# Attention scores through three shared two-bank PSUM slots, with the first pass's groups ahead of the second's and the logarithm in two parts

## The chip, the cores and the metric

One core of one Trainium2 chip runs the whole program in one launch. The metric is device microseconds of that launch. PE is TensorE (PEld its weight loads), DVE VectorE, ACT ScalarE, POOL GpSimd, SP the engine that issues most DMAs.

## The reference

A block of three layers on x of shape (4, 512, 128): half a mixture-of-experts layer (8 experts, top 1), attention with 16 heads of 8 channels, half a mixture-of-experts layer again, each on a layer norm of x. The change lies in the attention:

```python
L = einsum('bhqd,bhkd->bhqk', q, k) * scale
L_y = einsum('bhqd,bhkd->bhqk', q, k_y) * scale
agg = sum(exp(clip(L_y, -15, 15)) * mask, -1, keepdims=True) + EPS
r = log(abs(L) + EPS) - log(agg + EPS)
w = softplus(r) * mask
A = w / (sum(w, -1, keepdims=True) + EPS)
out = einsum('bhqk,bhkd->bhqd', A, v)
```

The mask is causal. So every head of every batch needs two score matrices of 512 x 512, lower triangle: L_y for agg, and L for the weights.

## The kernel before

The two expert layers (`ffn(0)`, `ffn(1)`) stand before and after the attention. The attention is written out by hand, engine by engine, as one loop of `END_STEP` steps `s` that each engine's program repeats in its own order; nothing is scheduled by a tool, and engines meet only in semaphores. A step of the first pass handles one pair of heads (`par` 0 and 1) of one batch, 32 steps in all; a step `v = s - LAG` of the second pass does the same 12 steps later, when agg of that batch is known and has been multiplied into q. So steps 0 to 11 hold the first pass alone, 12 to 31 both, 32 to 43 (`v` from `TAIL` = 20) the second alone.

*First pass.* `scores_a` (L1234): PE multiplies queries by keys y, four query tiles `i` of 128 rows against 128, 256, 384 or 512 keys, both heads at once in two row halves of the array, into bank pairs 0-1 and 2-3 in turn. `clip_scores` (L976, instruction L984): DVE clips and masks the tile, both heads in one instruction, into `CL[i]`. `first_pass` (L726, L732): ACT takes the exponential head by head with a running sum (each an ACTIVATE and an accumulator read); eight a step.

*Second pass.* `scores_b` (L1246, matmuls L1269): PE multiplies keys by scaled queries, transposed (keys in partitions). The lower triangle of a head is cut into three groups of 512, 512 and 256 columns (`SEG_J`), and group k of six is one head's (`par = k % 2`), in banks 4 and 5 in turn. `abs_scores` (L989, L1007): DVE ands off sign and masked elements, one instruction per head and group, into a buffer `weights(v)`. `second_pass` (L737, L741): ACT takes ln(1 + x) of the 2560 columns of both heads in one instruction. `weigh` (L1275, L1291): PE multiplies the weights of two steps (four heads in four column strips) by v, in fp32, in four pieces of 512, 384, 128 and 256 columns, which add up in bank 6. `av_out` (L744, L750) copies the sum on ACT; `weighed_t` (L1297, L1307) transposes it on PE into the bank of group 4; `heads_out` (L1011, L1017) copies it on DVE. `v_prefix` (L1311, L1319) makes prefix sums of v once a batch, in bank 7.

PE's order in a step is the table that matters: groups a0 b0 a1 b1 a2 b2 a3 b3 b4 b5, each b a single head's, with weighing pieces placed after numbered groups (`PIECES`). The waits that hold a bank are

```python
if a >= 2:
    pe.wait_ge(s_cl, a - 1)
...
elif c >= 2:
    pe.wait_ge(s_abs, c - 1)
```

From `TAIL` on another scheme holds: banks `TAIL_BANKS`, other weight buffers (`head_weights`), two sums in turn in banks 6 and 3 (`av_bank`), the heads leaving four steps late (`leaving`), and the last two batches' finishing one step later (`late`).

Beside these, steps 0 to 6 carry the second half of the projections: `project` (PE), `first_term` (ACT, L682), `remainder` (DVE, L951), `second_term` (ACT, L689: a bf16 copy of the remainder) and POOL's third term (L523). At the end `layer_norm(4)` (DVE: small operations, then twelve normalisations L813; PE: transposes L1108; ACT: copies), `gate`, `ranks` and `route(1, 0)` of the second expert layer are interleaved with the last steps (`LN_EARLY`, `TURN_EARLY`), and `normalise` (POOL, L591 and L593) and the projection back finish the last batch.

## Time and profile before

| what | us |
|---|---|
| median of 3 runs (lowest, highest) | 549.42 (549.25, 553.76) |
| the profiled execution's own time | 549.42 |
| its span, first to last instruction | 547.5 |
| busy in the span: PE, DVE, ACT, POOL | 371.3, 320.7, 293.0, 157.0 |
| mean granted TensorE clock | 0.769 |

The span is cut below where the stages of the attention begin: 149.6 (first score matmul), 201.4 (first clip of step 12), 356.1 (the first pass is done), 425.9 (end of the last mask) and 446.7 (start of the layer norm of the last batch). Busy times of one engine are unions: overlapping instructions count once. The granted clock is a share of 2.4 GHz; TensorE runs at 1.2 or 2.4 GHz, so 0.69 is a mean of the two levels.

### The profile page before, as it was taken

Reading aid. Unit: us, or ns where it says so; the run is one execution under the profiler, and the core shown is the slowest. Engines: PE = TensorE matmul, PEld = TensorE weight load, DVE = VectorE, ACT = ScalarE, POOL = GpSimd, SP = SyncE. Lnnn points to the kernel's source line nnn. Section 1 sums busy time; section 2 is a strip of 40 time slices with the busy share of each in tenths; the row PEclk is TensorE's granted clock in tenths of the full one; section 3 lists DMA queues with packets and bytes.
Section 4 is the critical chain, followed back from the end, with each engine's and each line's share of the span. In section 5 each row is a group of like instructions: output and inputs, shape, how many; then the busy total and the mean of one; then the engine's idle time right before and its main releaser. Section 6 shows DMA issues by size and latency. Waiting matters only on the chain.

```text
span 547.5 us, 8402 instructions
## 1 busy us (share of the span) xinstructions
PE 371.3 (68%) x2302; PEld 210.0 (38%) x2302; DVE 320.7 (59%) x789; ACT 293.0 (54%) x811; POOL 157.0 (29%) x248
## 2 busy tenths in 40 slices
PE   2602999816476357879787897887787571099990
PEld 2501999712332011223222332332332361089980
DVE  6630122165488899998988878865885455012113
ACT  2200445504399999987988677733663320035550
POOL 5474444403102340032001401014010047354441
PEclk9999999957787555778777575765986865579996
DMA  7035455226988930011000200002000042545535
GB/s 253 26 112 151 134 148 147 68 83 131 211 172 186 213 86 0 2 39 39 2 1 1 77 1 1 1 0 78 0 2 1 0 172 76 160 132 153 145 93 166
DMA packets 35332, 47.41 MB, mean 87 GB/s; under 512 B 4750, under 2 KB 21142, under 8 KB 35036
## 3 DMA queue, kind: packets, MB, share of 16 engines
q1 hardware_dynamic: 28380, 36.63, 26.3%
q0 software_dynamic: 3456, 7.12, 4.2%
q10 hardware_dynamic: 3456, 3.17, 2.1%
q8 instruction: 20, 0.33, 0.3%
q14 instruction: 20, 0.16, 0.1%
HBM read 22.88 MB, written 7.24 MB: 55 GB/s over the span
## 4 chain that ended last, share of the span: by engine, by line
PE 45%; DVE 23%; ACT 11%; issue 10%; DMA 5%; ACTq 5%; SPq 0%; DVEq 0%; POOL 0%; POOLq 0%
PE PS L1169 9%; PE PS L1291 9%; PE PS L1153 8%; DVE R L1007 7%; PE PS L1269 6%; ACT R L732 4%; DVE R L984 3%; PE PS L1319 3%; ACT CL L732 2%; DVE CL L984 2%; PE PS L1241 2%; DMA R<-R 2%; DVE R L813 2%; DVE X L931 2%; DVE R L794 2%
## 5 line engine op out<-in xcount | busy, mean ns | idle before, releaser
L1007 DVE TENSOR_TENSOR R<-PS,MB 128x512 int32<-128x512 int32 x183 | 104.0, 593 | 24.1 <-PE PS L1269 23.8
L741 ACT ACTIVATE R<-R 128x2560 f32<-128x2560 f32 (+1 forms) x32 | 71.6, 2236 | 27.0 <-DVE R L1007 26.9
L643 ACT ACTIVATE R<-PS,R 128x128 f32<-128x128 f32 x184 | 52.4, 368 | 56.7 <-PE PS L1153 39.6
L732 ACT ACTIVATE R<-R 128x128 f32<-128x128 f32 (+2 forms) x192 | 77.3, 409 | 9.0 <-DVE R L984 8.8
L1269 PE MATMUL PS<-QPS,R 64*128 64x512 bf16 (+3 forms) x256 | 68.0, 374 | 19.9 <-DVE R L1007 13.8
L984 DVE SCALAR_TENSOR_TENSOR R<-PS,MA 128x256 f32<-128x256 f32 (+2 forms) x96 | 64.4, 682 | 18.2 <-PE PS L1241 16.0
L1241 PE MATMUL PS<-R 64*128 64x128 bf16 (+3 forms) x256 | 52.6, 389 | 31.0 <-DVE R L984 19.5
L1291 PE MATMUL PS<-R,V 128*32 128x512 f32 (+3 forms) x488 | 63.9, 600 | 1.8 <-ACT QT L741 1.2
L513 POOL DMA_INDIRECT y_d<-R,dest x46 | 44.2, 961 | 54.7 <-DVE R L897 52.9
L1169 PE MATMUL PS<-R 128*128 x368 | 54.0, 290 | 0.0
L897 DVE COPY R<-PS 128x128 f32 (+1 forms) x46 | 13.4, 292 | 68.1 <-PE PS L1169 55.1
L1153 PE MATMUL PS<-R 128*128 128x128 f32 x368 | 51.9, 289 | 1.7 <-DVE R L889 1.7
L1269 PEld LDWEIGHTS PS<-QPS,R 64*128 64x128 bf16 x256 | 18.4, 100 | 89.4 <-DVE R L1007 74.8
L1153 PEld LDWEIGHTS PS<-R 128*128 128x128 f32 x368 | 47.9, 204 | 2.5 <-DVE R L889 2.5
L1169 PEld LDWEIGHTS PS<-R 128*128 128x128 f32 x368 | 45.2, 193 | 3.2
L732 ACT ACTIVATE CL<-CL 128x512 f32<-128x512 f32 x64 | 39.8, 625 | 7.3 <-DVE CL L984 7.0
L1142 PE MATMUL PS<-ident,R 128*128 128x128 f32 x46 | 8.9, 325 | 51.2 <-DMA R<-xs_d 51.2
L889 DVE COPY R<-PS (+2 forms) x12 | 8.0, 669 | 57.2 <-PE PS L1142 55.6
L984 DVE SCALAR_TENSOR_TENSOR CL<-PS,MA 128x1024 f32<-128x1024 f32 x32 | 38.9, 1217 | 1.3 <-ACT CL L732 1.3
L502 POOL DMA_INDIRECT xs_d<-R x32 | 31.2, 974 | 27.8 <-DVE R L850 19.0
L1241 PEld LDWEIGHTS PS<-R 64*128 64x128 bf16 x256 | 12.8, 99 | 68.0 <-DVE R L984 45.3
L732 ACT ACTIVATION_READ_ACCUMULATOR R<-R 128x1 f32 x192 | 37.0, 193 | 0.0
(156 smaller groups left out, 483.7 us busy)
## 6 DMA issues: line engine op xcount, KB each, us to landing
R<-w SPq DMA_DIRECT2D x38, 258.0 KB
R<-R SPq DMA_DIRECT2D x32, 256.0 KB, 7.4
R<-w SPq DMA_DIRECT2D x2, 2048.0 KB
R<-QPS SPq DMA_DIRECT2D x16, 256.0 KB, 4.4
QPS<-R SPq DMA_DIRECT2D x32, 128.0 KB, 2.4
R<-w ACTq DMA_DIRECT2D x8, 258.0 KB
R<-y_d SPq DMA_DIRECT2D x8, 256.0 KB, 3.6
R<-xs_d POOLq DMA_DIRECT2D x30, 64.5 KB, 2.6
```

The costliest lines, as they stand in the source:

```text
L502: pool.indirect_dma_start(xs_d, bass.IndirectOffsetOnAxis(posx[:, n:n + 1], 0), XN1_ROWS[:, n, :], None).then_inc(s_sct, 16)
L513: pool.indirect_dma_start(y_d, bass.IndirectOffsetOnAxis(dest[:, s:s + 1], 0), YO[:, s, :], None).then_inc(s_yd, 16)
L643: last = act.activation(HT[:, k % 2, c * P:(c + 1) * P], PS[:, k % 2, c * P:(c + 1) * P], ACT.Gelu, bias=W1[:, k, F + c:F + c + 1])
L732: act.activation(CL[i][:, par, 0:n], CL[i][:, par, 0:n], ACT.Exp, scale=SCALE, accum_out=aggf[:, ds(s + (2 * i + par) * STEPS, 1)])\
L741: last = act.activation(w, w, ACT.Ln, bias=1.0, scale=1.0)
L984: dve.scalar_tensor_tensor(out=CL[i][:, :, 0:n], in0=PS[:, bank:bank + 2, 0:n], scalar=-CLIP, in1=spread(MA[:, SEQ - n:SEQ].rearrange("p ( ...
L1007: dve.tensor_tensor(head_weights(v, par)[:, at:at + n].bitcast(i32), PS[:, bank, 0:n].bitcast(i32), MB[:, SEG_MASK[g]:SEG_MASK[g] + n], AL ...
L1153: last = pe.matmul(PS[:, s % 2, c * P:(c + 1) * P], W1[:, s % RING, c * P:(c + 1) * P], XT[:, s // 4 % 2, (s % 4) * P:(s % 4 + 1) * P], st ...
L1169: last = pe.matmul(PS[:, 6 + s % 2, 0:P], HT[:, s % 2, c * P:(c + 1) * P], W2[:, ds(e * F + c * P, P)], start=False, stop=c == FC - 1)
L1241: last = pe.matmul(PS[:, 2 * (i % 2) + par, 0:n], QS[rows, hp, (b * TB + i) * P:(b * TB + i + 1) * P], YS[rows, hp, b * SEQ:b * SEQ + n], ...
L1269: last = pe.matmul(PS[:, b_bank(k, alone), at:at + n], KS[rows, hp, (b * TB + j) * P:(b * TB + j + 1) * P], QPS[rows, b % 2, hp, j * P:SEQ ...
L1291: last = pe.matmul(PS[quad:quad + QUAD, av_bank(v), j * P:SEQ], VF[:, head:head + QUAD], head_weights(u, par)[:, J_OFF[j]:J_OFF[j] + SEQ - ...
```

## The change

One numbering of score groups for both passes: group n of the program goes to slot `slot(n)`, two banks each (0-1, 2-3, 4-5); only the first two are used for the first 21 groups, while the projections still need banks 4 and 5. A group holds both heads of a pair side by side in the two banks. The first pass has three groups a step (tile 3; tiles 2 and 0; tile 1), the second pass three (as before, but two heads together), so six in a step with both, in the order a0 b0 a1 b1 a2 b2. A group is filled when DVE has read the one three (at first two) before it, counted by one semaphore `s_read`. The weighing pieces stand behind a0, b0 and a1. The logarithm comes in two parts: columns 0 to 511 of both heads after b0's mask, the rest after b2's. The separate scheme from `TAIL` on goes, and so do `late` and the fourth weight buffer. The second terms of the second projection half move from ACT to POOL. `layer_norm(4)` moves from step 43 to step 45 on DVE (behind the last batch's denominators), its transposes behind the projection back, and the first routing part behind the loop.

```diff
+Y_TILES = (((3, 0),), ((2, 0), (0, 384)), ((1, 0),))
+Y_N = (512, 512, 256)
+SLOTS = (slice(0, 2), slice(2, 4), slice(4, 6))
+TWO_SLOTS = 7
+AV_BANK = 6
-LN_EARLY = (NB - 1) * HP + LAG - 1 + HP
-TURN_EARLY = (NB - 1) * HP + N_AT + 1
+LN_EARLY = (NB - 1) * HP + N_AT
+TURN_EARLY = (NB - 1) * HP + P_AT
...
+    return v - 3 if v % 2 == 1 and 0 <= v - 3 < STEPS else None
+def fills_before(s):
+    return 3 * min(s, STEPS) + 3 * max(0, min(s - LAG, STEPS))
+def a_fill(s, g):
+    return fills_before(s) + (2 * g if s >= LAG else g)
+def b_fill(v, g):
+    return fills_before(v + LAG) + (2 * g + 1 if v + LAG < STEPS else g)
+def slot(n):
+    return n % 2 if n < 3 * TWO_SLOTS else (3 * TWO_SLOTS + 2 - n) % 3
+def ao_fill(v):
+    return b_fill(v, 2) if v < STEPS else fills_before(v + LAG)
+HEADS_IN = {ao_fill(v): leaving(v) + 2 for v in range(STEPS + 3) if leaving(v) is not None}
...
+            for at in (SEQ - P, SEQ):
+                pool.affine_select(out=MA[:, at:at + P], in_=MA[:, at:at + P], compare_op=ALU.is_ge,
...
+                    if m >= 6:
+                        pool.wait_ge(s_rem, m + 1)
+                        pool.tensor_copy(SP3[u][:, 1, c * SEQ:(c + 1) * SEQ], REM[:, c, :]).then_inc(s_mid, 1)
...
-                if 1 <= s < 7:
-                    second_term(5 + s)
...
+            def logs(v, part):
+                act.wait_ge(s_read, b_fill(v, (0, 2)[part]) + 1)
+                w = weights(v)[:, :, (0, SEQ)[part]:(SEQ, HEAD_W)[part]]
+                act.activation(w, w, ACT.Ln, bias=1.0, scale=1.0).then_inc(s_ln, 1)
...
+                if 1 <= v <= STEPS:
+                    logs(v - 1, 1)
+                if s <= STEPS and leaving(v) is not None:
+                    av_out(leaving(v))
                 if s < STEPS:
-                    first_pass(s, range(TB))
+                    exponentials(s, 0)
                 if 0 <= v < STEPS:
-                    second_pass(v)
+                    logs(v, 0)
+                if s < STEPS:
+                    exponentials(s, 1)
+                    exponentials(s, 2)
...
+            def clip_scores(s, g):
+                n = Y_N[g]
+                dve.wait_ge(s_pa, 6 * s + 2 * (g + 1))
+                if s:
+                    dve.wait_ge(s_e, 8 * (s - 1) + Y_EXPS[g])
...
+                    out=CL[g][:, :, :], in0=PS[:, SLOTS[slot(a_fill(s, g))], 0:n], scalar=-CLIP,
+                    in1=spread(mask, 1, 2), op0=ALU.max, op1=ALU.min).then_inc(s_read, 1)
...
+                dve.tensor_tensor(
+                    weights(v)[:, :, at:at + n].bitcast(i32),
+                    PS[:, SLOTS[slot(b_fill(v, g))], 0:n].bitcast(i32),
+                    spread(mask, 1, 2), ALU.bitwise_and).then_inc(s_read, 1)
...
+            def slot_free(n):
+                if n == 3 * TWO_SLOTS:
+                    pe.wait_ge(s_hi, 12)
+                    pe.wait_ge(s_rem, 12)
+                elif n >= 2:
+                    pe.wait_ge(s_read, n - (1 if n < 3 * TWO_SLOTS else 2))
+                    if n - 3 in HEADS_IN:
+                        pe.wait_ge(s_ao, HEADS_IN[n - 3])
...
+                pe.wait_ge(s_ln, 2 * v + (3 if piece == 0 else 4))
+                if piece == 0 and v:
+                    pe.wait_ge(s_aot, v // 2)
...
+                for g in range(3):
+                    if s < STEPS:
+                        scores_a(s, g)
+                    if s < STEPS and g == 0 and leaving(v) is not None:
+                        weigh(leaving(v), 2)
+                    if s < STEPS and g < 2 and leaving(v + 1) is not None:
+                        weigh(leaving(v + 1), g)
+                    if g == 2 and leaving(v) is not None:
+                        weighed_t(leaving(v))
                     if 0 <= v < STEPS:
-                        scores_b(v, k, s >= STEPS)
+                        scores_b(v, g)
+                    if s < STEPS and g == 0 and leaving(v) is not None:
+                        weigh(leaving(v), 3)
+                    if s >= STEPS and g == 0 and leaving(v) is not None:
+                        weigh(leaving(v), 2)
+                        weigh(leaving(v), 3)
+                    if s >= STEPS and g != 1 and leaving(v + 1) is not None:
+                        weigh(leaving(v + 1), g // 2)
```

What this moves is shown in three places. The first is PE in a step with both passes in which weighing begins. Before (L1241 a first-pass group, L1269 a second-pass group, L1291 a weighing piece), from the step's last first-pass group on:

```order
L1241 MATMUL PS<-R 128x512 x2
L1269 MATMUL PS<-QPS,R 128x128
L1269 MATMUL PS<-QPS,R 128x384
L1291 MATMUL PS<-R,V 32x512 x4
L1269 MATMUL PS<-QPS,R 128x256
L1291 MATMUL PS<-R,V 32x384 x4
L1269 MATMUL PS<-QPS,R 128x256
L1291 MATMUL PS<-R,V 32x128 x4
```

Now (L1253 first pass, L1268 second pass, L1286 weighing), the whole step:

```order
L1253 MATMUL PS<-R 128x512 x2
L1286 MATMUL PS<-R,V 32x512 x4
L1268 MATMUL PS<-QPS,R 128x512 x2
L1253 MATMUL PS<-R 128x384 x2
L1253 MATMUL PS<-R 128x128 x2
L1286 MATMUL PS<-R,V 32x384 x4
L1268 MATMUL PS<-QPS,R 128x128 x2
L1268 MATMUL PS<-QPS,R 128x384 x2
L1253 MATMUL PS<-R 128x256 x2
L1268 MATMUL PS<-QPS,R 128x256 x2
```

The pieces have moved from between the small single-head groups at the end of a step to behind the large two-head groups at its start.

The second place is DVE in one step with both passes. Before (L984 a clip, L1007 a mask):

```order
L984 SCALAR_TENSOR_TENSOR R<-PS,MA 128x256 [waits exp_summed,ly_ready]
L1007 TENSOR_TENSOR R<-PS,MB 128x512 [waits av_done,l_ready]
L984 SCALAR_TENSOR_TENSOR R<-PS,MA 128x512 [waits exp_summed,ly_ready]
L1007 TENSOR_TENSOR R<-PS,MB 128x512 [waits l_ready]
L984 SCALAR_TENSOR_TENSOR R<-PS,MA 128x768 [waits exp_summed,ly_ready]
L1007 TENSOR_TENSOR R<-PS,MB 128x512 [waits av_done,l_ready]
L984 SCALAR_TENSOR_TENSOR CL<-PS,MA 128x1024 [waits exp_summed,ly_ready]
L1007 TENSOR_TENSOR R<-PS,MB 128x512 [waits l_ready]
L1007 TENSOR_TENSOR R<-PS,MB 128x256 [waits av_done,l_ready]
L1007 TENSOR_TENSOR R<-PS,MB 128x256 [waits l_ready]
```

Now (L993 a clip, L1008 a mask):

```order
L993 SCALAR_TENSOR_TENSOR CL<-PS,MA 128x1024 [waits exp_summed,ly_ready]
L1008 TENSOR_TENSOR R<-PS,MB 128x2x512 [waits av_done,l_ready]
L993 SCALAR_TENSOR_TENSOR R<-PS,MA 128x1024 [waits exp_summed,ly_ready]
L1008 TENSOR_TENSOR R<-PS,MB 128x2x512 [waits av_done,l_ready]
L993 SCALAR_TENSOR_TENSOR R<-PS,MA 128x512 [waits exp_summed,ly_ready]
L1008 TENSOR_TENSOR R<-PS,MB 128x2x256 [waits av_done,l_ready]
```

Ten instructions over 5120 elements a partition have become six over the same 5120, the largest first.

The third place is PE in the last stretch, where a pair of steps' heads are transposed. Before (L1307 the transposes):

```order
L1269 MATMUL PS<-QPS,R 128x128
L1269 MATMUL PS<-QPS,R 128x384
L1307 MATMUL PS<-ident,R 128x36 x4
L1269 MATMUL PS<-QPS,R 128x256 x2
L1269 MATMUL PS<-QPS,R 128x512 x2
```

Now (L1299 the transposes):

```order
L1268 MATMUL PS<-QPS,R 128x128 x2
L1268 MATMUL PS<-QPS,R 128x384 x2
L1299 MATMUL PS<-ident,R 128x36 x4
L1268 MATMUL PS<-QPS,R 128x256 x2
L1268 MATMUL PS<-QPS,R 128x512 x2
L1286 MATMUL PS<-R,V 32x512 x4
```

The order around the transposes is the same; what differs is the wait in front of the next step's 512-wide group, which before was for DVE's copy of these heads and now is for the group three before it.

## Rows read from the trace of the kernel before

**Rows 1.** Busy us of each engine (x instructions), PEclk, DMA share, GB/s, five stretches

```profile
149.60:201.40 51.80, 30.91 (x133) 11.10 (x134) 44.33 (x65) 50.23 (x204) 15.11 (x26) 0.66 0.83 177
201.40:356.10 154.70, 125.64 (x724) 41.91 (x721) 135.59 (x239) 127.61 (x357) 22.21 (x49) 0.69 0.05 15
356.10:425.90 69.80, 56.28 (x364) 21.88 (x363) 48.03 (x107) 31.11 (x20) 11.53 (x26) 0.73 0.06 16
425.90:446.70 20.80, 14.02 (x108) 11.40 (x100) 9.83 (x45) 7.39 (x10) 3.75 (x6) 0.79 0.11 30
446.70:547.50 100.80, 59.27 (x455) 53.24 (x455) 26.47 (x102) 29.89 (x97) 44.56 (x53) 0.75 0.49 143
```

**Rows 2.** Waits, second stretch (201.4 to 356.1): us in total, times, longest

```profile
PEld PS L1269 <- DVE R L1007: 55.8, 73, 1.7
...
ACT R L741 <- DVE R L1007: 11.2, 18, 1.1
...
DVE R L1007 <- PE PS L1269: 9.2, 12, 1.1
...
DVE R L984 <- PE PS L1241: 9.2, 10, 2.7
```

**Rows 3.** Waits, third stretch (356.1 to 425.9)

```profile
DVE R L1007 <- PE PS L1269: 14.6, 13, 2.1
...
DVE QT L1007 <- PE PS L1269: 6.8, 6, 1.9
...
PE PS L1269 <- DVE R L1017: 3.5, 3, 1.2
```

**Rows 4.** Timeline of PE and DVE, one step: start us, us, engine line operation

```profile
276.25 1.93 PE L1291 MATMUL PS<-R,V 128*32 128x512 f32 x8
...
278.12 0.39 PE L1269 MATMUL PS<-QPS,R 64*128 64x256 bf16 x1
...
278.44 1.51 PE L1291 MATMUL PS<-R,V 128*32 128x384 f32 x8
...
280.30 0.42 DVE L1007 TENSOR_TENSOR R<-PS,MB 128x256 int32<-128x256 int32 x1 [1.12 <-PE PS L1269]
```

**Rows 5.** Groups by shape, DVE, second stretch: busy us, mean ns | idle before

```profile
L1007 DVE TENSOR_TENSOR R<-PS,MB 128x512 int32<-128x512 int32 x80 | 54.5, 682 | 0.1
...
L984 DVE SCALAR_TENSOR_TENSOR CL<-PS,MA 128x1024 f32<-128x1024 f32 x20 | 24.3, 1215 | 0.0
...
L1007 DVE TENSOR_TENSOR R<-PS,MB 128x256 int32<-128x256 int32 x40 | 16.7, 418 | 9.3 <-PE PS L1269 9.2
...
L984 DVE SCALAR_TENSOR_TENSOR R<-PS,MA 128x256 f32<-128x256 f32 x20 | 8.2, 408 | 4.8 <-PE PS L1241 4.7
```

**Rows 6.** Timeline of DVE, two masks back to back

```profile
239.63 1.01 DVE L1007 TENSOR_TENSOR R<-PS,MB 128x512 int32<-128x512 int32 x2
```

**Rows 7.** Timeline of ACT, a second term and the instruction behind it; a halved logarithm

```profile
160.05 0.62 ACT L689 ACTIVATE QPS<-R 128x512 bf16<-128x512 f32 x1
...
160.57 0.37 ACT L694 ACTIVATE QT<-PS 128x256 f32<-128x256 f32 x1
...
402.09 1.26 ACT L741 ACTIVATE R<-R 128x1280 f32<-128x1280 f32 x1
...
403.25 1.26 ACT L741 ACTIVATE QT<-QT 128x1280 f32<-128x1280 f32 x1
```

**Rows 8.** Timeline of ACT, DVE and PE, after the last mask

```profile
431.74 0.60 ACT L750 ACTIVATE R<-PS 128x512 f32<-128x512 f32 x1 [0.96 <-PE PS L1291]
...
434.98 0.36 DVE L1017 COPY R<-PS 128x72 f32<-128x72 f32 x2
...
435.49 1.89 PE L1307 MATMUL PS<-ident,R 128*128 128x36 f32 x8 [3.82 <-DVE R L1017]
```

**Rows 9.** Busy us of each engine as in rows 1, two single steps

```profile
201.40:207.65 6.25, 3.95 (x19) 0.83 (x15) 6.09 (x10) 5.20 (x22) 0.00 (x0) 0.50 0.00 0
...
331.70:341.12 9.42, 6.71 (x36) 3.02 (x35) 8.14 (x16) 7.79 (x19) 1.20 (x1) 0.50 0.00 1
```

More of the change, by code:

```diff
@@ L1092, in _ @@
                     layer_norm(4, XN1)
+            route(1, 0)
             layer_norm(5, XN1)
@@ L1266, in scores_b @@
+            def scores_b(v, g):
+                b, hp, n = v // HP, v % HP, b_fill(v, g)
+                slot_free(n)
                 at = 0
                 for j in SEG_J[g]:
-                    n = SEQ - j * P
-                    last = pe.matmul(PS[:, b_bank(k, alone), at:at + n],
-                                     KS[rows, hp, (b * TB + j) * P:(b * TB + j + 1) * P],
-                                     QPS[rows, b % 2, hp, j * P:SEQ], start=True, stop=True)
-                    at += n
@@ L1273, in scores_b @@
-                last.then_inc(s_pb, 1)
+                    w = SEQ - j * P
+                    for par in range(2):
+                        rows = slice(64 * par, 64 * par + KROWS)
+                        last = pe.matmul(PS[:, SLOTS[slot(n)], :][:, par, at:at + w],
+                                         KS[rows, hp, (b * TB + j) * P:(b * TB + j + 1) * P],
+                                         QPS[rows, b % 2, hp, j * P:SEQ], start=True, stop=True)
+                        if j == SEG_J[g][-1]:
+                            last.then_inc(s_pb, 1)
```

227 lines of the change are left out of this document (71 added, 156 removed).

## Prediction

> **What bounds the kernel now.** I read the busy time of the engines by stage first, then who waited for whom in each stage, then the durations, and last the timeline of single steps. Attention runs from 149.6 to 446.7 us, in four stretches; the two feed-forward parts around it are not touched, and the last 100.8 us are taken as unchanged [rows 1]. In the first stretch (12 steps of the first pass alone, 51.80 us) ACT is busy for 50.23 us: it is the bound. In the second (20 steps with both passes, 154.70 us, 7.7 us a step) DVE has 135.59 us of work, PE 125.64 at a granted clock of 0.69, ACT 127.61: three nearly equal loads, so the waits between them count. DVE's idle time there is 154.70 - 135.59 = 19.1 us, and 9.2 + 9.2 us of it is waiting for PE's score matmuls; PE in turn waits for DVE to free banks, ACT 11.2 us for the last mask [rows 2]. In the third stretch (12 steps of the second pass alone, 69.80 us) DVE has 48.03 us of work and waits 14.6 + 6.8 us for PE [rows 1, 3]. PE is busy for 56.28 us.
>
> Why DVE waits for PE is seen in one step [rows 4]. At 276.25 PE starts the 512-wide weighing piece (1.93 us); the next mask group's matmul begins at 278.12, the next piece (1.51 us) follows, and DVE, which had been left one clip and two masks, stands idle for 1.12 us before 280.30. The score groups are small and the pieces stand between single heads' groups.
>
> **Part by part.** *Fewer, larger DVE reads.* Masks of both heads become one instruction (six to three a step), four clips become three; the elements stay. Two masks back to back, 682 and 418 ns long, take 1.01 us together, so neighbours overlap by 90 ns [rows 5, 6]. From 682 ns (512 wide) to 1215 ns (1024 wide) is 533 ns for 512 elements, so the fixed part is 682 - 533 = 149 ns, of which 149 - 90, about 60 ns, are paid per instruction. Four fewer per step: 0.24 us x 20 steps = 4.9 us in the second stretch; three fewer in the third: 0.18 x 12 = 2.2 us. In the first stretch it is hidden under ACT. The Trainium skill (VectorE: DVE Perf Modes, "The TRN2 errata — SBUF-src ops pay a fixed extra latency per instruction") charges a PSUM read 120 cycles beside its elements, an estimate of 0.125 us each at 0.96 GHz. By that the two terms would be 10 and 4.5 us, and the forecast some 7 us lower; the overlap in the rows halves the charge, and I go by the rows.
>
> *Second term moved.* The six bf16 copies of the second projection half leave ACT for POOL. One takes 0.62 us and the next instruction starts 0.52 us after it [rows 7], so 6 x 0.52 = 3.1 us go from the stretch in which ACT is the bound. POOL is busy for only 15.11 of 51.80 us there [rows 1], which hides its copies (behind them in its queue stand the third terms, then the sums of agg, which wait for ACT's step 7 anyway); without that cover they would delay the stacks by as much. Against it, the first group is now the 1024-wide one: ACT's first exponential waits for a clip of 1215 ns instead of 408 [rows 5], +0.8. Sum -2.3; bounds -3.9 (the DVE saving counts too) and +1.
>
> *Logarithm in two parts.* Two parts of 1280 columns already occur: 1.26 us each, 1.16 apart [rows 7], 2.32 us for the pair. I have no row for the same gap after a whole one; by the 0.10 overlap of these two, a split costs ACT 0.1 us a step, 2 us in the second stretch. It lies beside DVE's work as long as ACT has idle time (27 us there [rows 1]). In return the part that a weighing waits for is done earlier.
>
> *Shared slots and PE's order.* All score groups now rotate through three slots of two banks. A group may be filled when DVE has read the third group before it, so two groups are always ahead, up to 2.3 us of DVE work, and a weighing piece is issued behind a first-pass group instead of between single heads. Walk through two steps, PE at 1.2 GHz. Behind the 512-wide piece DVE has two 512-element groups (about 0.6 us each) and one of 1024 (1.13): 2.3 us; the piece takes 1.9 and the next group about 0.65 until DVE can read it, 0.3 uncovered. The 384-wide piece waits for the second log part, which ACT ends some 1.7 us after the last mask; then 1.5 + 0.65, against three groups of 1024 (3.4): 0.5 uncovered. The eight transposes (1.89 us [rows 8]) and their group against 1.13 + 0.6: 0.6 uncovered. Together 1.4 us per two steps at 1.2 GHz; at 2.4 GHz the durations halve and nothing is uncovered. A mean clock of 0.69 means 1.2 GHz for (1 - 0.69) / 0.5 = 62% of the time: 0.9 us per two steps, 8 us over nine pairs. Four steps' worth of prefix matmuls, the steps in which ACT is the longer engine, and the start I put at 5 us more. So 13 of the 19.1 us idle stay: -6. Bounds: none goes (0), or all but 2 go (-17). The stretch: -4.9 - 6 = -11.
>
> *The last twelve steps.* Before, the first group of a step waits for the copy of transposed heads made just ahead of it, since it shares the bank (the 3.5 us line of [rows 3]); now that wait comes three groups later. The special order at stage change (other weight buffers, one more step of lag) goes as well. I take 6.5 of the 21.4 us of DVE idle as gone, plus the 2.2 of fewer instructions: -8.7; bounds +3 (the old five-bank scheme had more room) and -18.
>
> *The end.* Before, the copy of heads at 434.98 is queued behind the layer norm's twelve normalisations on DVE, and the last transposes, whose operand ACT copied at 431.74 to 432.34, start only at 435.49 [rows 8]: 3.1 us. Now the layer norm follows the copy and lies beside POOL's normalising and the projection. The last weighing waits for a 1536-wide log part instead of a whole one: about -1.0. Given back: the layer norm's transposes and the first routing part stand behind the projection, +1.3. Sum -2.8; bounds -5 and +2. No DMA is issued by what moves; SP's load of the second layer's weights waits for the last projection, which comes no later.
>
> *At no cost:* one more mask fill on POOL at the start, beside x's normalising.
>
> **Sum.** -2.3 - 11 - 8.7 - 2.8 = -24.8. The profiled execution took 549.42 us, 1.92 more than its span of 547.5, and is the median run itself: 549.4 - 24.8 = 524.6 us.
>
> **Rivals.**
> 1. *Stalls only move (547 us).* ACT becomes the bound: 127.6 + 2 us of work in the second stretch against 130.7 for DVE. For it: the two are that close. Against: both lie 24 us below the stretch's 154.7. What DVE saves would return as idle time, and only ACT's 2.3 us would remain.
> 2. *The shared ring exposes the weighing (568 us, slower).* One in-order ring serves both passes, so each uncovered piece holds both. If PE stays at 1.2 GHz and each pair of steps exposes 1.93 + 1.51 + 1.89 us, that is 2.67 us of idle a step: 130.7 + 18 x 2.67 = 178.7, +24 in the second stretch; with no gain in the third, -2.3 + 24 - 2.8 = +19. It decides from 1.6 us of idle a step, if the third gains nothing: 130.7 + 18 x 1.6 = 159.5 makes up for the other terms. For it: a step at 0.50 took 9.42 us with 8.14 of DVE work. Against: another at 0.50, without weighing, ran at 6.25 with 6.09 [rows 9], and the order leaves two groups ahead. The Trainium skill (TensorE: Matmul & The Clock Gate, "A second HAM failure mode: psum-queue depth-cycling") says that cycling through PSUM banks lets TensorE idle briefly and its clock swing; the 0.69 here fits that already, and if the new ring lowers it, this rival's mechanism has its clock.
> 3. *PE at 1.2 GHz throughout, pieces covered as walked (534 us).* The 1.4 us come in all pairs (+5 on my term) and the third stretch gains about 4 us less.
> 4. *Idle time vanishes (505 us).* PE at 2.4 GHz: second stretch 133, third 52, so -2.3 - 22 - 18 - 2.8 = -45.
>
> **How the numbers follow.** Forecast 0.52, rival 1 0.14, rival 2 0.09, rival 3 0.12, rival 4 0.13. The forecast's own range is 512 to 537. Rivals 3 and most of 4 and half of 1 are taken in: 505 to 546. About 1% (5.5 us) is what a measurement can tell. Faster by over 1%: 0.52 + 0.12 + 0.13 and a little of rival 1 = 0.79; slower by over 1%: 0.09 and a little more, 0.10; within 1%: 0.11.
>
> **What would show it.** Right: the first stretch ends near 199 us with ACT still full; masks of 2x512 take about 1.2 us; DVE's idle time in the second stretch falls from 19 to about 13 us and the stretch to some 144; the third falls to about 61; the copy of the last heads no longer stands behind the normalisations. Wrong: second-stretch DVE idle at 19 or more with waits for PE's groups behind weighing pieces, a granted clock below 0.6, ACT gapless, or a third stretch of 70 us.

## The result, and the profile after

The changed kernel takes 513.84 us (median of 12 runs, 505.94 to 516.25), the kernel before 552.86 us beside it (12 runs, 549.01 to 555.99). The ratio is 0.9248, 95% interval 0.9199 to 0.9297: faster. The ratios here and below are of the fast runs alone, those within 1.5% of the fastest of the same kernel (5 of these 12, the profiled one not among them), and so not the quotients of the medians. The profiled execution took 515.24 us with a span of 513.6, against 549.42 and 547.5: 33.9 us less span, where the prediction had 24.8.

Busy time of each engine by stretch, as in [rows 1] (span, then PE, PEld, DVE, ACT, POOL with instructions, PEclk, DMA share, GB/s); the stretches end at the same events as those of before, but the first starts here at the first clip, and in [rows 1] at the first score matmul, which stands at 148.90 here:

```profile
149.60:200.50 50.90, 29.99 (x130) 11.73 (x128) 42.60 (x53) 46.36 (x194) 18.79 (x32) 0.67 0.84 178
200.50:338.40 137.90, 99.94 (x723) 40.57 (x720) 127.56 (x159) 127.38 (x379) 22.35 (x48) 0.78 0.06 16
338.40:391.30 52.90, 45.04 (x373) 19.12 (x371) 44.30 (x71) 33.66 (x33) 11.84 (x26) 0.88 0.08 21
391.30:409.10 17.80, 11.61 (x86) 8.93 (x85) 10.65 (x45) 5.97 (x8) 2.66 (x5) 0.81 0.29 102
409.10:513.60 104.50, 60.43 (x464) 54.47 (x463) 26.74 (x103) 29.87 (x97) 45.82 (x54) 0.76 0.47 126
```

Against [rows 1] the second, third and fourth are shorter by 16.8, 16.9 and 3.0 us, and the last is longer by 3.7. The first is 51.6 us from its first score matmul, 0.2 shorter; attention also starts 0.7 us earlier. In the second, DVE's work fell by 8.0 us to 127.56 and its idle time from 19.1 to 10.3. In the third the work fell by 3.7 and the idle time from 21.8 to 8.6: there the change gave most beyond the forecast. PE's mean granted clock rose from 0.69 to 0.78 and from 0.73 to 0.88.

DVE's mask and clip groups by shape in the second stretch, as in [rows 5] (count | busy us, mean ns | idle before them, who ended most of it):

```profile
L1008 DVE TENSOR_TENSOR R<-PS,MB 128x1024 int32<-128x1024 int32 x40 | 48.7, 1216 | 3.2 <-PE PS L1268 3.0
...
L993 DVE SCALAR_TENSOR_TENSOR CL<-PS,MA 128x1024 f32<-128x1024 f32 x20 | 24.1, 1206 | 2.7 <-PE PS L1253 2.6
L1008 DVE TENSOR_TENSOR R<-PS,MB 128x512 int32<-128x512 int32 x20 | 13.7, 685 | 4.9 <-PE PS L1268 4.9
```

A mask of both heads takes 1216 ns, as was forecast; DVE still waits a little ahead of masks. Its wait for PE there (us in total, times, longest), to set beside [rows 2]:

```profile
DVE R L1008 <- PE PS L1268: 7.9, 12, 0.9
```

DVE's 9.2 + 9.2 us of waiting for PE have become 7.9 for masks, 0.9 at most each, and 2.6 for clips. A timeline of PE and DVE, first the transposes of one pair of steps, then those of a later pair with the 512-wide weighing piece that follows (start us, us, engine, line, operation, idle time before it):

```profile
250.77 1.05 PE L1299 MATMUL PS<-ident,R 128*128 128x36 f32 x8 [0.38 <-DVE R L993]
...
294.73 1.89 PE L1299 MATMUL PS<-ident,R 128*128 128x36 f32 x8 [0.82 <-DVE R L993]
...
297.01 0.69 DVE L1008 TENSOR_TENSOR R<-PS,MB 128x512 int32<-128x512 int32 x1 [0.71 <-PE PS L1268]
...
298.46 1.94 PE L1286 MATMUL PS<-R,V 128*32 128x512 f32 x8
...
300.79 1.23 DVE L1008 TENSOR_TENSOR R<-PS,MB 128x1024 int32<-128x1024 int32 x1 [0.21 <-PE PS L1268]
```

The eight transposes at 294.73 take 1.89 us, and DVE waits 0.71 us for the group behind them, near the 0.6 of the prediction's walk. It goes with the clock: in seven of the nine pairs of steps the transposes run at a granted clock of 0.50, take 1.89 or 1.90 us, and DVE waits 0.70 or 0.71 us for that group, 4.9 us in all; in the other two (at 250.77 and 309.01) they run at 1.00, take 1.05 us, and DVE does not wait there. The 512-wide weighing piece (1.94 us at 298.46) leaves 0.21 us uncovered, but two instructions of a batch's finishing (0.69 us each) stand ahead of DVE's clip in this step; over the stretch the masks of 1024 elements wait 3.0 us for PE, up to 0.9 at a time. Before, a piece had left 1.12.

In the first stretch the waits show what the prediction did not expect:

```profile
DVE CL L993 <- PE PS L1253: 9.9, 5, 4.0
...
ACT CL L739 <- DVE CL L993: 5.4, 4, 2.2
```

ACT is busy for 46.36 of 50.90 us and waits for clips, which wait for PE's first score group of a step. The longest of DVE's waits, 4.0 us, ends where the stretch begins, so 5.8 of the 9.9 us lie inside it.

### The profile page after: what moved, and what is told of

Same layout as the page of the kernel before. It is cut to its first block, busy times and chain, and to the rows that moved or that the text cites. A ratio compares the mean times of both kernels' runs of the same rounds, so it can differ in the third digit from the quotient of the medians.

```text
span 513.6 us, 8259 instructions
## 1 busy us (share of the span) xinstructions
PE 332.3 (65%) x2302; PEld 204.8 (40%) x2302; DVE 308.4 (60%) x661; ACT 289.9 (56%) x834; POOL 161.8 (32%) x255
## 4 chain that ended last, share of the span: by engine, by line
PE 42%; DVE 20%; issue 15%; ACT 9%; DMA 6%; ACTq 5%; POOL 2%; SPq 0%; DVEq 0%; POOLq 0%
PE PS L1171 10%; PE PS L1155 9%; PE PS L1286 5%; DVE R L993 5%; DVE R L1008 5%; ACT R L739 4%; PE PS L1299 4%; PE PS L1268 3%; ACT CL L739 2%; DMA R<-R 2%; DVE CL L993 2%; PE PS L1210 2%; DVE X L940 2%; DVE R L803 2%; PE PS L1168 1%
## 5 line engine op out<-in xcount | busy, mean ns | idle before, releaser
L1008 DVE TENSOR_TENSOR R<-PS,MB 128x1024 int32<-128x1024 int32 (+1 forms) x96 | 98.4, 1038 | 16.1 <-PE PS L1268 15.7
L747 ACT ACTIVATE R<-R 128x1024 f32<-128x1024 f32 x64 | 80.2, 1263 | 13.5 <-DVE R L1008 13.2
L739 ACT ACTIVATE R<-R 128x384 f32<-128x384 f32 (+2 forms) x192 | 77.1, 407 | 0.6
L1253 PE MATMUL PS<-R 64*128 64x512 bf16 (+3 forms) x256 | 40.4, 372 | 34.5 <-DVE R L1008 14.1
L993 DVE SCALAR_TENSOR_TENSOR R<-PS,MA 128x1024 f32<-128x1024 f32 x64 | 59.7, 949 | 0.8 <-ACT R L739 0.8
L1286 PE MATMUL PS<-R,V 128*32 128x256 f32 (+3 forms) x512 | 56.7, 531 | 3.7 <-ACT R L747 3.7
L906 DVE COPY R<-PS 128x128 f32 (+1 forms) x46 | 13.4, 292 | 69.1 <-PE PS L1171 55.9
L1268 PE MATMUL PS<-QPS,R 64*128 64x512 bf16 (+3 forms) x256 | 37.0, 338 | 16.1 <-DVE CL L993 8.3
L993 DVE SCALAR_TENSOR_TENSOR CL<-PS,MA 128x1024 f32<-128x1024 f32 x32 | 38.7, 1210 | 12.5 <-PE PS L1253 12.4
L1253 PEld LDWEIGHTS PS<-R 64*128 64x128 bf16 x256 | 12.0, 103 | 63.9 <-DVE R L1008 25.5
L1268 PEld LDWEIGHTS PS<-QPS,R 64*128 64x128 bf16 x256 | 9.9, 96 | 61.0 <-issue 19.7
```

What stands on the lines that cost most here:

```text
L739: act.activation(e, e, ACT.Exp, scale=SCALE, accum_out=aggf[:, ds(s + (2 * i + par) * STEPS, 1)])\
L747: act.activation(w, w, ACT.Ln, bias=1.0, scale=1.0).then_inc(s_ln, 1)
L993: dve.scalar_tensor_tensor(out=CL[g][:, :, :], in0=PS[:, SLOTS[slot(a_fill(s, g))], 0:n], scalar=-CLIP, in1=spread(mask, 1, 2), op0=ALU.ma ...
L1008: dve.tensor_tensor(weights(v)[:, :, at:at + n].bitcast(i32), PS[:, SLOTS[slot(b_fill(v, g))], 0:n].bitcast(i32), spread(mask, 1, 2), ALU. ...
L1253: last = pe.matmul(PS[:, SLOTS[slot(n)], :][:, par, at:at + (i + 1) * P], QS[rows, hp, (b * TB + i) * P:(b * TB + i + 1) * P], YS[rows, hp ...
L1268: last = pe.matmul(PS[:, SLOTS[slot(n)], :][:, par, at:at + w], KS[rows, hp, (b * TB + j) * P:(b * TB + j + 1) * P], QPS[rows, b % 2, hp, ...
```

## Experiments

The theory: three slots let PE stand two groups ahead of DVE, and this covers the weighing. The rivals: the order of the pieces, the number of DVE instructions, the split logarithm, or the clock. Each time below is a median with its ratio to the kernel before, measured beside it. Dots in the code mark what is left out. Each run's windows have the columns of the first table.

**Only two slots.** `slot(n)` stays at n % 2.

```diff
-TWO_SLOTS = 7
+TWO_SLOTS = 10 ** 6
...
-                    if n - 3 in HEADS_IN:
-                        pe.wait_ge(s_ao, HEADS_IN[n - 3])
+                    if n - 2 in HEADS_IN:
+                        pe.wait_ge(s_ao, HEADS_IN[n - 2])
```

> The changed kernel with its score groups rotating through two slots of two banks to the end instead of three from step 7 on. Theory (the third slot lets PE stand two groups ahead, and this covers the weighing pieces and transposes): DVE's idle time in the stretch of both passes goes back from 10 to 19 us or more and in the last twelve steps from 9 to 15 us or more, so 528 to 545 us. Rival A (order and fewer instructions do it, the slot is not needed): within 3 us of 514. Rival B (the third stretch's gain is the special tail order's removal alone): only the stretch of both passes grows, the third stays at 53 us. The first stretch, which has two slots either way, stays at 51 us by all.

533.1 us, ratio 0.9699 (0.9611 to 0.9787). Its second and third stretch:

```profile
199.20:351.40 152.20, 108.43 (x723) 41.35 (x722) 128.75 (x159) 129.74 (x381) 22.85 (x50) 0.72 0.05 15
351.40:409.60 58.20, 49.62 (x373) 21.22 (x372) 44.69 (x71) 33.09 (x31) 11.17 (x24) 0.80 0.07 19
```

DVE's idle time is 152.20 - 128.75 = 23.5 and 13.5 us, where the changed kernel has 10.3 and 8.6. The theory holds: without the third slot the two stretches are 14.3 and 5.3 us longer. The idle time of the third stretch rises to 13.5, below the 15 that was expected: of the 16.9 us won there the slot is only a part.

**One logarithm a step.**

```diff
-                act.wait_ge(s_read, b_fill(v, (0, 2)[part]) + 1)
-                w = weights(v)[:, :, (0, SEQ)[part]:(SEQ, HEAD_W)[part]]
-                act.activation(w, w, ACT.Ln, bias=1.0, scale=1.0).then_inc(s_ln, 1)
+                if part == 0:
+                    return
+                act.wait_ge(s_read, b_fill(v, 2) + 1)
+                w = weights(v)[:, :, 0:HEAD_W]
+                act.activation(w, w, ACT.Ln, bias=1.0, scale=1.0).then_inc(s_ln, 2)
...
-                pe.wait_ge(s_ln, 2 * v + (3 if piece == 0 else 4))
+                pe.wait_ge(s_ln, 2 * v + 4)
```

> The changed kernel with the logarithm of a step as one instruction of 2x1280 behind the last mask, in the place of its second part. Theory (the split lets a weighing start before the last mask's log and shortens the end): ACT saves 0.1 us a step, about 2 us of its 127, but PE's first pieces wait longer, +1 to +5 us in the stretch of both passes, +2 to +5 in the last twelve steps and about +1 at the end: 518 to 525 us. Rival A (the split only costs ACT, whose 127 us are now as long as DVE's): 511 to 513 us. Rival B (the split decides the third stretch): third stretch above 62 us.

558.55 us, ratio 1.0144 (1.0049 to 1.0239): the whole gain is gone, and the time is far above the 518 to 525 us of the theory.

```profile
200.80:362.50 161.70, 107.02 (x726) 38.85 (x722) 127.92 (x159) 123.70 (x355) 22.32 (x48) 0.70 0.05 14
362.50:434.50 72.00, 52.56 (x370) 19.52 (x368) 44.76 (x72) 32.56 (x26) 11.81 (x26) 0.74 0.06 15
```

```profile
DVE R L1010 <- PE PS L1270: 31.9, 12, 4.2
PEld PS L1288 <- ACT R L749: 28.3, 9, 3.8
```

The waits are those of the second stretch (us in total, times, longest). PE stops 9 times, 3 us each, at a weighing piece (L1288) for the log (L749); the score groups behind that piece come late, and DVE waits 31.9 us. The third stretch alone grew by 19.1 us, so rival B is right there, and the second by 23.8. Whether the split itself or the early place of the pieces asks for it was open, hence the next two.

**One logarithm, later pieces; then the split put back.** Both runs put pieces 0 and 1 behind the middle second-pass group of the even step and 2 and 3 behind the first of the odd step. In steps with both passes:

```diff
-                    if s < STEPS and g == 0 and leaving(v) is not None:
-                        weigh(leaving(v), 2)
-                    if s < STEPS and g < 2 and leaving(v + 1) is not None:
-                        weigh(leaving(v + 1), g)
...
                     if s < STEPS and g == 0 and leaving(v) is not None:
+                        weigh(leaving(v), 2)
                         weigh(leaving(v), 3)
+                    if s < STEPS and g == 1 and leaving(v + 1) is not None:
+                        weigh(leaving(v + 1), 0)
+                        weigh(leaving(v + 1), 1)
```

In the last steps the condition `s >= STEPS and g != 1` with one piece becomes `s >= STEPS and g == 1` with both. The first run has the whole log besides.

> As the run with one logarithm (558.6 us), but with the weighing pieces behind second-pass groups by twos: pieces 0 and 1 behind the middle group of the even step in all steps, 2 and 3 behind the first group of the odd step. So no piece stands in PE's queue ahead of the log that feeds it. Theory A (the split was needed only because the pieces stand early: with a whole log PE stops at the first piece until DVE's last mask and 2.3 us of log are over, with the two filled slots run dry): back to 510 to 518 us, the stretch of both passes 134 to 139 us, the last twelve steps 55 to 60. Theory B (the split itself is the gain: a 2.3 us block of ACT holds the exponentials and through them DVE's clips): above 530 us, the stretch of both passes over 150. Half-way, 518 to 530: both.

531.69 us, ratio 0.9612 (0.9535 to 0.9688). Second and third stretch and the end:

```profile
200.80:339.10 138.30, 97.33 (x724) 38.07 (x721) 127.08 (x159) 123.01 (x355) 22.26 (x48) 0.76 0.06 16
339.10:404.40 65.30, 47.99 (x372) 20.45 (x371) 44.34 (x71) 32.53 (x26) 11.77 (x26) 0.80 0.06 17
404.40:425.90 21.50, 13.39 (x82) 9.80 (x81) 10.66 (x45) 6.82 (x8) 2.66 (x5) 0.62 0.27 96
```

The second stretch is back at 138.30 with a whole log: there theory A is right, the split is needed only because the pieces stand early. The third stays at 65.30 and the end at 21.50, so the total stands above theory A's 510 to 518. ACT's work in the second fell to 123.01 us without shortening it.

> The run with one logarithm and late pieces (531.7 us, last twelve steps 73.7 us) with the logarithm in two parts again; pieces 0 and 1 stand behind the middle group of the even step in all steps. Theory A (in the last twelve steps, which have no exponentials, the split itself is the gain: the first part is done before the last mask, so the pieces wait for 1.5 us of log and not 2.3, and ACT's copy of the weighed heads does not hold the whole log): last twelve steps 55 to 60 us, 509 to 515 us. Theory B (the late, paired place of the pieces costs the time there): last twelve steps above 68 us, 520 us or more.

509.41 us, ratio 0.9245 (0.9179 to 0.931):

```profile
199.20:333.80 134.60, 97.10 (x726) 39.56 (x722) 127.12 (x159) 125.29 (x374) 22.31 (x48) 0.77 0.06 17
333.80:384.40 50.60, 42.64 (x369) 18.76 (x368) 44.03 (x71) 34.36 (x39) 11.83 (x26) 0.90 0.08 22
384.40:401.60 17.20, 11.01 (x85) 8.32 (x84) 10.59 (x44) 5.96 (x8) 2.66 (x5) 0.80 0.26 92
```

Theory A: with nothing changed but the split, the third stretch falls by 14.7 us to 50.60 and the end by 4.3. (The expectation's 73.7 us for the last twelve steps is counted from another mark than the 65.30.) The second stretch falls by 3.7 as well, but profiles of the same attention code differ by 3.1 there (last section). The waits of the third stretch show how: with the whole log PE's weight loads for the pieces (L1288) wait 13.4 us for the log, ACT waits 21.7 us for the weighed sum, whose copy stands ahead of the next log, and DVE waits 20.3 us for score groups; with the split these are 6.7, 5.5 and 5.9 us. That these steps have no first-pass group which could cover a wait for the log is the likely reason why the second stretch does not need the split; it is argued, not shown.

**Pieces by twos** with the split log, in the steps with both passes only (the diff above without its last-steps part).

> The changed kernel with the four weighing pieces of a pair of steps issued by twos behind a second-pass group (pieces 0 and 1 behind the middle group of the even step, 2 and 3 behind the first group of the odd step) instead of one by one behind first-pass groups; only the steps with both passes are changed. Theory (one piece at a time is covered by the two groups that stand ahead, two in a row are not: 1.93 + 1.51 us at 1.2 GHz against 2.3 us of DVE work): DVE's idle time there from 10 to 18 to 25 us, so 521 to 530 us; third stretch stays at 53. Rival (three slots cover the pieces wherever they stand): within 3 us of 514.

510.73 us, ratio 0.9282 (0.9196 to 0.9368).

```profile
199.30:336.90 137.60, 102.20 (x728) 40.79 (x724) 127.31 (x159) 125.21 (x374) 22.33 (x48) 0.71 0.06 16
336.90:386.70 49.80, 42.00 (x368) 18.02 (x366) 44.11 (x72) 34.43 (x39) 11.83 (x26) 0.93 0.08 22
```

The theory falls: two pieces in a row cost nothing. The second stretch is as long as the changed kernel's (137.60) at a mean clock of 0.71 where that had 0.78, so the mean clock of a stretch does not tell its length; the clock at single places, as at the transposes above, does cost time.

**Masks a head at a time.**

```diff
-                mask = MB[:, SEG_MASK[g]:SEG_MASK[g] + n].rearrange("p (o n) -> p o n", o=1)
-                dve.tensor_tensor(
-                    weights(v)[:, :, at:at + n].bitcast(i32),
-                    PS[:, SLOTS[slot(b_fill(v, g))], 0:n].bitcast(i32),
-                    spread(mask, 1, 2), ALU.bitwise_and).then_inc(s_read, 1)
+                mask = MB[:, SEG_MASK[g]:SEG_MASK[g] + n]
+                for par in range(2):
+                    last = dve.tensor_tensor(
+                        weights(v)[:, par, at:at + n].bitcast(i32),
+                        PS[:, 2 * slot(b_fill(v, g)) + par, 0:n].bitcast(i32),
+                        mask, ALU.bitwise_and)
+                last.then_inc(s_read, 1)
```

> The changed kernel with each mask group read by two DVE instructions, one a head, instead of one: 3 more instructions a step over 32 steps, the same elements, the same slots and waits. Read DVE's busy time: at 60 ns an instruction (the prediction's figure) +3.6 us in the stretch of both passes and +2.2 in the last twelve steps; at 100 ns (what the whole change saved, 8.1 us for 80 instructions) +6.0 and +3.6; at 125 ns +7.5 and +4.5. Time: theory (DVE is the bound with 10 us idle, so each added us counts nearly in full) +6 to +11 us, 520 to 525; rival (the added work fills idle time) within 3 us of 514.

513.27 us, ratio 0.9337 (0.9254 to 0.942).

```profile
200.30:340.70 140.40, 105.04 (x723) 39.17 (x720) 131.19 (x219) 128.43 (x379) 22.34 (x48) 0.74 0.06 16
340.70:393.90 53.20, 45.67 (x377) 19.31 (x379) 46.58 (x108) 33.73 (x34) 11.83 (x26) 0.87 0.08 21
```

DVE's work rose by 131.19 - 127.56 = 3.63 us for 60 more instructions and 46.58 - 44.30 = 2.28 for 37: 60 and 62 ns each, the prediction's price. The stretches are 2.5 and 0.3 us longer in this profile, but the median is that of the changed kernel: the theory that each added us counts in full falls.

**The second terms back on ACT.**

```diff
+                if 1 <= s < 7:
+                    second_term(5 + s)
...
-                    if m >= 6:
-                        pool.wait_ge(s_rem, m + 1)
-                        pool.tensor_copy(SP3[u][:, 1, c * SEQ:(c + 1) * SEQ], REM[:, c, :]).then_inc(s_mid, 1)
```

> The changed kernel with the six bf16 copies of the second projection half back on ACT instead of POOL. Theory A (ACT is no longer full in the first stretch, 46.4 us of 50.9, because DVE waits 12.4 us there for PE's score groups; the copies fill ACT's idle time): first stretch 50 to 52 us, the time within 2 us of 514. Theory B (the prediction's: ACT sets the first stretch, each copy counts 0.52 us): ACT's work there 49.5 us, the stretch 53 to 54.5 us, the time about 517.

514.78 us, ratio 0.9279 (0.9201 to 0.9358). Its first stretch:

```profile
150.50:203.80 53.30, 28.63 (x130) 11.38 (x128) 42.89 (x53) 49.45 (x200) 15.10 (x26) 0.69 0.79 170
```

Theory B: 3.09 us more work of ACT make the stretch 2.4 us longer than in the first profile of the changed kernel (3.5 than in the second, below). In the total, 514.78 against theory B's 517, it is lost in the spread.

**The projections one step later**, PE's `project` and `q_v_rows` of the second half behind the next step's middle first-pass group:

```diff
-                if s < 6:
-                    project(6 + s)
-                if s < 4:
-                    q_v_rows(4 + s)
...
+                    if 1 <= s < 7 and g == 1:
+                        project(5 + s)
+                    if 1 <= s < 5 and g == 1:
+                        q_v_rows(3 + s)
```

> The changed kernel with the second half's projections and the query and value rows issued by PE one step later, behind the middle first-pass group, instead of ahead of the step's first group. Theory A (in the early steps DVE waits for the first score group because it is queued behind these matmuls, up to 3 us): first stretch from 50.9 to 47 to 49 us, ACT nearly full again, all else the same: 510 to 512 us. Rival (the wait is for one of only two slots, or for what feeds the projections): first stretch stays at 50 us or more, because ACT's copies of the projections then come late instead.

514.11 us, ratio 0.9284 (0.9215 to 0.9353).

```profile
149.80:199.60 49.80, 27.12 (x130) 10.41 (x128) 43.14 (x54) 46.34 (x194) 18.76 (x32) 0.74 0.87 181
```

49.80 us, as in other runs with the old place (49.80 in the second profile of the changed kernel, below): the rival. Which wait keeps ACT from being full in this stretch stays open.

**Pieces by twos and projections later**, both edits in one kernel.

> The run with paired pieces (510.7 us) together with the later projections: if the two edits are independent, 510.7 less what the later projections alone give against 513.8; by theory A of that run 507 to 509 us. Rival (what is won in the first stretch is lost again because the stretch of both passes then starts with less prepared): 510 us or more.

510.91 us, ratio 0.9201 (0.9109 to 0.9293): the same as by twos alone.

**W2 later.** The last stretch, which the prediction took as unchanged, is 3.7 us longer. In it DVE waits for the last part's ranks; this timeline of the changed kernel shows it (POOL's first scatter, DVE's wait, the first padding write):

```profile
410.00 1.09 POOL L508 DMA_INDIRECT xs_d<-R  x1 [10.55 <-DVE R L859]
...
423.57 0.19 DVE L856 TENSOR_TENSOR R<-PS,erow 128x32 f32<-128x32 f32 x1 [6.78 <-remote]
...
425.47 1.42 ACTq L373 DMA_DIRECT2D xs_d<-R  x2
```

The same in the kernel before (L847 is there what L856 is after; its last layer norm starts at 446.71, here at 409.07):

```profile
445.60 1.09 POOL L502 DMA_INDIRECT xs_d<-R  x1 [4.91 <-DVE R L850]
...
452.50 0.96 POOL L502 DMA_INDIRECT xs_d<-R  x1 [2.04 <-DVE R L850]
...
455.30 0.19 DVE L847 TENSOR_TENSOR R<-PS,erow 128x32 f32<-128x32 f32 x1 [1.15 <-PE PS L1132]
```

Before, POOL paused for 2.04 us for the second part, and DVE waited 1.15 us; now POOL scatters without a pause and DVE waits 6.78.

```diff
             sp.wait_ge(s_pr, NB)
+            sp.wait_ge(s_cnt, 2)
             sp.dma_start(W2, w2_in).then_inc(s_w2, 16)
```

> The changed kernel with SP's load of the second layer's W2 held until the expert counts of that layer are there (s_cnt), so that its 2 MB do not move beside the scatters. In all profiled runs of the new order DVE waits 4.7 to 9.6 us for the last part's ranks while POOL scatters (before the change 1.15 us), and the first loads of scattered rows start 28.9 to 30.8 us after the last layer norm instead of 26.9. Theory A (the earlier W2 load does it): DVE's wait falls to about 1 us, the padding writes start at 10 to 11 us after the layer norm's start, and the time falls by 2 to 3 us unless the late W2 is waited for. Theory B (W2 has nothing to do with it): the wait stays above 4 us, the time at 513 us or more, because the load then lies beside the loads of rows.

511.26 us, ratio 0.9292 (0.9215 to 0.9369).

```profile
417.58 0.19 DVE L857 TENSOR_TENSOR R<-PS,erow 128x32 f32<-128x32 f32 x1 [6.73 <-remote]
```

The wait is 6.73 us: theory B, the W2 load is not the cause of it. (The time lies below the 513 us that theory B gave; the last stretch of this profile is 105.9 us.)

**Routing first.** This is the run with later pieces and the logarithm in two parts (509.41 us), with one thing more: DVE does the layer norm's scalar steps and four rows ahead of the last heads, PE transposes and gates these four ahead of the last batch's transposes, and DVE routes them while PE projects (DVE's and PE's loops, the edits of the pieces left out; ACT's copies follow):

```diff
+                if s == LN_EARLY - 1:
+                    layer_norm(4, XN1, range(TB))
                 if s == LN_EARLY:
-                    layer_norm(4, XN1)
-            route(1, 0)
+                    normalised_rows(range(TB, 3 * TB), XN1)
+                if s == LN_EARLY + 1:
+                    route(1, 0)
...
-                if s == TURN_EARLY:
+                if s == LN_EARLY:
...
-                    layer_norm(4, XN1)
-            gate(1, 0, *ROUTE_TILES[1][0])
-            ranks(1, 0)
+                    layer_norm(4, XN1, (0,))
+                    gate(1, 0, *ROUTE_TILES[1][0])
+                if s == LN_EARLY + 1:
+                    ranks(1, 0)
+                if s == TURN_EARLY:
+                    layer_norm(4, XN1, (1, 2))
```

> The run with late pieces and the logarithm in two parts (509.4 us) with the first part of the second routing taken ahead of the last batch's projection: DVE does the layer norm's scalar steps and its first four rows while it waits for the last heads (4.0 us idle), PE transposes these four and gates them ahead of the last batch's own transposes, and DVE routes them while PE projects. Theory A (what ends attention is POOL's chain of 16 scatters, which starts 13.8 us after the last heads' copy): the first scatter comes 5 to 8 us earlier; POOL then stops for the second part, as it did before the change, so that the last part's ranks are not held up and the padding writes start 10 to 11 us after the last layer norm: 503 to 507 us. Theory B (the last layer norm and what follows it set the loads, the first scatters have slack): the first scatter comes earlier, the loads of rows do not, 508 to 511 us.

503.5 us (6 runs, 500.3 to 505.73), ratio 0.9149 (0.9109 to 0.9189), with the changed kernel beside it:

> The changed kernel once more, unaltered, on the same chip and against the same runs as the version beside it: 510 to 516 us, stages within 3 us of its first profile (its runs spread from 506 to 516). It tells whether the other version is faster by more than that spread, and whether the length of the stretch of both passes (137.5 us in most profiles, 134.3 in two) and of the second layer's feed-forward part belong to the code or to the run.

512.44 us (6 runs, 504.03 to 514.65). The version with the routing first, from the second stretch on, and its timeline:

```profile
198.70:333.80 135.10, 98.07 (x728) 39.23 (x726) 127.04 (x159) 124.98 (x373) 22.26 (x48) 0.75 0.06 17
333.80:383.70 49.90, 42.47 (x369) 18.53 (x368) 43.94 (x71) 34.35 (x39) 11.80 (x26) 0.90 0.08 22
383.70:398.90 15.20, 10.87 (x82) 8.07 (x81) 10.98 (x45) 5.78 (x8) 4.71 (x7) 0.78 0.09 17
398.90:498.70 99.80, 59.84 (x469) 53.94 (x468) 26.23 (x103) 30.08 (x98) 43.61 (x53) 0.79 0.49 148
```

```profile
396.67 1.09 POOL L508 DMA_INDIRECT xs_d<-R  x1 [4.41 <-DVE R L864]
...
404.75 0.96 POOL L508 DMA_INDIRECT xs_d<-R  x1 [3.22 <-DVE R L864]
...
408.22 0.19 DVE L861 TENSOR_TENSOR R<-PS,erow 128x32 f32<-128x32 f32 x1 [1.73 <-PE PS L1142]
...
410.11 0.36 ACTq L373 DMA_DIRECT2D xs_d<-R  x1
```

The changed kernel again, all five stretches:

```profile
148.80:198.60 49.80, 28.21 (x130) 10.84 (x128) 42.68 (x53) 46.31 (x194) 18.80 (x32) 0.67 0.87 182
198.60:336.60 138.00, 100.41 (x723) 40.55 (x720) 127.52 (x159) 127.44 (x379) 22.35 (x48) 0.78 0.06 16
336.60:389.60 53.00, 45.14 (x373) 19.21 (x372) 44.29 (x72) 33.78 (x34) 11.83 (x26) 0.88 0.08 21
389.60:407.40 17.80, 11.60 (x86) 8.88 (x85) 10.66 (x45) 5.97 (x8) 2.66 (x5) 0.81 0.29 100
407.40:510.30 102.90, 60.91 (x465) 54.85 (x464) 26.79 (x103) 29.98 (x97) 45.91 (x54) 0.75 0.45 129
```

Theory A: the first scatter comes 13.0 us after the last mask (383.7 to 396.67) instead of 18.7, POOL pauses for 3.22 us for the second part, DVE waits 1.73 us, the padding writes start 11.2 us after the last layer norm (398.94), and the last stretch is 99.80 us. Against the run with later pieces, from which it differs by the routing alone, the end is 2.0 us shorter (17.20) and the last stretch 3.8 (103.6 there), at a ratio of 0.9149 after 0.9245 (intervals 0.9109 to 0.9189 and 0.9179 to 0.931). Against the changed kernel's second profile it has 2.6 us less at the end and 3.1 in the last stretch; the 3.1 in the third come with the later pieces (50.60 without the routing), and the 2.9 in the second are no larger than what the run with W2 later shows (134.80) with the changed kernel's attention as it is. Five of the changed kernel's six runs are slower than all six of this version, but the fastest, 504.03, lies among them: that the loss in the last stretch is gone is shown by the profiles, how much the whole gains over the changed kernel is not settled.

## Why the prediction held, and where its steps missed

513.84 lies in the range and in the forecast's own, 10.8 us below the figure. As a change it is more: 39.0 us between the medians and 33.9 between the profiled spans, against 24.8. The second and third stretch gave 5.8 and 8.2 us more than their terms; the first gave 2.1 less, and the last lost 3.7 that no term had, which hides part of the miss. By its steps:

- *Fewer DVE reads (-4.9 and -2.2).* The price of 60 ns is shown (60 and 62 ns with the masks split). That it counts in full is not: with 97 instructions put back, 5.9 us of work, the median did not move (513.27 us). The Trainium skill (VectorE: DVE Perf Modes, "The TRN2 errata — SBUF-src ops pay a fixed extra latency per instruction") would have 125 ns by the estimate from its 120 cycles; the measurement decides for half. DVE's work fell by 8.0 us all the same: 80 instructions make 4.8, and two additions that had taken 1228 ns and take 278 another 1.9 (last section); the rest was not traced.
- *Idle time of the second stretch (-6).* Measured -8.8. Its reason, two groups ahead by the third slot, is shown by the run with two slots. The walk's 0.6 us behind the transposes at 1.2 GHz and nothing at 2.4 is what the trace shows (0.70, seven times of nine). That single pieces behind first-pass groups matter is wrong (paired pieces).
- *The logarithm in two parts.* This step failed most. It was priced as 0.1 us a step of ACT's time, hidden, against a return that has no price but 1.0 us at the end. ACT's price is about right: 125.29 - 123.01 = 2.3 us for 20 steps (later pieces, split and whole). But the return is 14.7 us of the third stretch and 4.3 at the end by the runs with later pieces, and with the early pieces the second stretch depends on it too (161.70 with a whole log).
- *The last twelve steps (-8.7).* Measured -16.9. The forecast credited the shared bank and the special order, and said nothing of the log, which is worth 14.7 there with the later pieces, nor of the third slot, worth 5.3; how much the removed special order gave by itself was not tried.
- *First stretch (-2.3).* From the first score matmul to the first clip of step 12 it is -0.2 and -1.2 in two profiles (the second from 148.07 to 198.63). The second terms' -3.1 is shown as a length of 2.4 to 3.5 us; what takes it back stays open, with ACT's waits for clips. "ACT still full" is wrong: 46.36 of 50.90 us.
- *The end (-2.8).* -3.0 by its own mark, the last layer norm, but the mark was wrong: the first scatter gained only 1.0 us (19.7 us after the last mask before, 18.7 now), as the first routing part stands behind the projection. The last stretch, taken as unchanged, then lost 3.7 and 2.1 us in two profiles; with the routing first that loss is gone (99.80 against 100.80 before).

Of the rivals, the first (ACT becomes the bound) does not hold: 4.4 us less work of ACT left the second stretch at 138.30. The second, the exposed weighing, did not come: the second stretch has 10.3 us of idle time where it needed 1.6 a step. With a whole log something like it stands, at 558.55 us, but what holds the ring there is the wait for the log (28.3 us), not the length of the pieces. The third had PE at 1.2 GHz throughout, and the mean clock rose instead; the wait it gave to the transposes is there in seven pairs. The fourth, no idle time at 505 us, lies 8.8 us from the measured time where the forecast lies 10.8: its second stretch of 133 did not come (137.9), its third of 52 nearly did (52.9).

## What to carry over

When PE's queue holds work that waits for a slow producer, look first at where that work stands against the producer's end; splitting the producer and moving its user are two answers to one wait, and here either alone did in the stretch with both passes, while in the last twelve steps only the split did. Here the depth of the ring of shared slots paid, 14.3 and 5.3 us for the third slot, while 97 instructions more on an engine with some idle time left the median where it was. Mark the end of a stage at the event that the next one really waits for, here the first scatter and not the last layer norm.

## What was not expected of the hardware

The addition of two SBUF tensors of 64 columns on DVE takes 0.28 us, or 1.23 when it starts just behind an addition on POOL. Before, then after:

```profile
271.67 1.20 POOL L591 TENSOR_TENSOR R<-R 128x512 f32<-128x512 f32 x1 [21.17 <-DVE R L1017]
...
271.77 1.23 DVE L1063 TENSOR_TENSOR rt<-rt,R 128x64 f32<-128x64 f32 x1
```

```profile
266.78 0.28 DVE L1066 TENSOR_TENSOR rt<-rt,R 128x64 f32<-128x64 f32 x1
266.82 1.30 POOL L600 TENSOR_TENSOR R<-R 128x512 f32<-128x512 f32 x1 [18.45 <-DVE R L1020]
```

In the first pair POOL starts 0.10 us ahead and DVE's end falls 0.13 us behind POOL's; in the second DVE starts 0.04 us ahead. That agrees with the Trainium skill (SBUF — State Buffer, "SBUF: two separate sides"): DVE and GpSimd share a pair of ports, and whichever starts first holds it for its whole instruction, against an operation of DVE with two SBUF inputs. A start 0.14 us earlier against POOL's is worth 0.95 us.

DVE's wait for the last ranks was 4.7 to 9.6 us in the profiles in which POOL scatters from the first part to the second without a pause, and 1.15 and 1.73 us in the two in which POOL pauses. PE's last recorded matmul of the ranks ends at 417.56 in the changed kernel, 6.0 us before DVE goes on. What holds the signal was not settled.

The stretch of both passes took 137.6 to 138.3 us in seven profiles of the versions with three slots, covered pieces and whole masks, and 134.6 to 135.1 in three, one of them (W2 later) with the attention code of the changed kernel. Part of it is seen at the transposes: DVE's waits behind them come to 4.9 us in the changed kernel, and to 2.5, 1.8 and 2.1 in the runs with W2 later, with later pieces and with the routing first, in which fewer pairs have their transposes at a granted clock of 0.50. Why the clock differs there, and the rest of the difference, was not settled.
